# Four moves of order in a fused LoRA and expert kernel: first loads, first hidden store, last weight conversions, warming products

## The diff under test

Four things. The first piece of x goes out as SyncE's first load, and the first piece of the first layer's weights moves from SyncE to ScalarE's queue in its place. Of the warming matmuls 8 are left of 10. SyncE issues the store of sample 0's hidden rows (`store_turned_hidden`) ahead of its wait until all turned rows are stored; that wait now stands after it, ahead of the load of sample 0's residual rows. On ScalarE the conversion of the last down chunks for sample B - 2 (`last_down`) stands ahead of the result copy of sample B - 3 (`finish`).

```diff
-WARM = 10
+WARM = 8
...
-            load_l0(0)
-            load_l0(1)
-            for k in range(1, KD):
+            for k in range(KD):
                 sp.dma_start(xk(xg[0], k), xk(x_t[0], k)).then_inc(x_first[k], 16)
                 load_l0(k + 1)
             load_l0(KD + 1)
...
-                if start == 0:
-                    load_resid(0)
-                elif start != 1:
+                if start is None or start > 1:
 
                     sp.wait_ge(d_seeded, s - 1)
                     load_resid(s - 1)
                 store_turned_hidden(s, n)
+                if start == 0:
+                    sp.wait_ge(nat_stored, 16 * NQ * G)
+                    load_resid(0)
...
             store_turned(G - 1)
-            sp.wait_ge(nat_stored, 16 * NQ * G)
             for s in range(4):
                 step(s, s % 2, start=s)
...
-            act.dma_start(xk(xg[0], 0), xk(x_t[0], 0)).then_inc(x_first[0], 16)
+            act.dma_start(l0_raw[:, l0_piece(0)], l0_w[:, l0_piece(0)]).then_inc(l0_loaded[0], 16)
...
             tail_hidden_high(B - 2, 0, hid_t)
-            finish(B - 3, 1)
...
             last_down(B - 2)
+            finish(B - 3, 1)
             tail_hidden_high(B - 1, 1, last_hid_t)
```

## The program it belongs to

```python
# first layer: base weight plus a LoRA mix of 8 adapters of rank 16, and the residual
h    = einsum('btc,erc->bter', x, As)
x    = x + einsum('btc,oc->bto', x, W_base) + b_base + 2.0 * einsum('bter,eor,be->bto', h, Bs, cond_8)
# second layer: one of 8 experts per sample, gated, hidden width 1024, and the residual
e    = argmax(cond_8, axis=-1)
up   = einsum('bsd,bhd->bsh', x, W_up[e])   + b_up[e][:, None, :]
gate = einsum('bsd,bhd->bsh', x, W_gate[e]) + b_gate[e][:, None, :]
out  = x + einsum('bsh,bdh->bsd', silu(up) * gate, W_down[e]) + b_down[e][:, None, :]
```

## The kernel as it stood

| what | before |
|---|---|
| median of 3 runs (lowest, highest) | 682.62 us (682.57, 682.94) |
| profiled execution: its time, its span | 683.09 us, 681.4 us |
| TensorE matmul busy | 662.7 us, 97% of the span |
| VectorE busy, ScalarE busy | 366.5 us (54%), 299.3 us (44%) |
| DMA, mean over the span | 215 GB/s |

### Its profile

How to read it: one execution, slowest core, us unless ns; L and a number is a source line. 1 busy time by engine, 2 the same in 40 slices (tenths; PEclk the granted TensorE clock), 3 DMA queues, 4 the chain that set the end, 5 groups by cost and what they waited for, 6 DMA issues and landing times.

```text
span 681.4 us, 11224 instructions
## 1 busy us (share of the span) xinstructions
PE 662.7 (97%) x2890; PEld 544.7 (80%) x2890; DVE 366.5 (54%) x504; ACT 299.3 (44%) x433; POOL 54.0 (8%) x109
## 2 busy tenths in 40 slices
PE   8999999999499999999999999999999999999987
PEld 5888888888388888888888888888888887888865
DVE  3878886642236545545433736334748494636533
ACT  5233323331236445735434636335556673536522
POOL 0000000011001200120000210000313030100000
PEclk9999999999699999999999999999999999999998
DMA  7488888568746964796335786335889898833341
GB/s 278 127 254 269 291 253 259 180 198 277 219 139 228 301 212 175 226 317 195 115 115 181 248 291 185 108 108 188 291 260 378 280 366 296 295 108 108 92 136 50
DMA packets 78419, 146.49 MB, mean 215 GB/s; under 512 B 7105, under 2 KB 43074, under 8 KB 76482
## 3 DMA queue, kind: packets, MB, share of 16 engines
q1 hardware_dynamic: 58656, 82.60, 38.2%
q0 software_dynamic: 13888, 54.53, 23.8%
q10 hardware_dynamic: 5858, 9.20, 4.0%
HBM read 104.35 MB, written 41.94 MB: 215 GB/s over the span
## 4 chain that ended last, share of the span: by engine, by line
PE 91%; DMA 5%; DVE 1%; SPq 1%; ACT 1%; issue 0%; ACTq 0%
PE bank L954 31%; PE bank L955 30%; PE bank L956 30%; DMA nat_scratch<-turned 1%; DMA late<-hid_scratch 1%; DMA hid_scratch<-late 1%; DMA xg<-x_t 1%; DMA x_scratch<-xg 0%; DVE xg L792 0%; DMA early<-x_scratch 0%; SPq L252 0%; DVE w_lo L740 0%; DVE hid_split L848 0%; SPq L302 0%; ACT w_hi L545 0%
## 5 line engine op out<-in xcount | busy, mean ns | idle before, releaser
L496 ACT ACTIVATE bank<-bias 128x512 f32 (+1 forms) x128 | 76.6, 600 | 102.7 <-DVE hidden L834 78.0
L954 PE MATMUL bank<-w_hi,hid_split 128*128 128x512 f32 x240 | 94.8, 395 | 9.3 <-DVE hid_split L848 9.3
L954 PE MATMUL bank<-w_hi,x_split_even 128*128 128x512 f32 x256 | 99.6, 389 | 0.0
L955 PE MATMUL bank<-w_lo,x_split_even 128*128 128x512 f32 x256 | 99.6, 389 | 0.0
L954 PE MATMUL bank<-w_hi,x_split_odd 128*128 128x512 f32 x256 | 99.6, 389 | 0.0
L955 PE MATMUL bank<-w_lo,x_split_odd 128*128 128x512 f32 x256 | 99.6, 389 | 0.0
L956 PE MATMUL bank<-w_hi,x_split_odd 128*128 128x512 f32 x256 | 99.6, 389 | 0.0
L956 PE MATMUL bank<-w_hi,x_split_even 128*128 128x512 f32 x256 | 99.6, 389 | 0.0
L955 PE MATMUL bank<-w_lo,hid_split 128*128 128x512 f32 x240 | 94.5, 394 | 0.0
L956 PE MATMUL bank<-w_hi,hid_split 128*128 128x512 f32 x240 | 94.3, 393 | 0.0
L512 ACT ACTIVATE hid_split<-late 128x1024 fp32r<-128x1024 f32 x30 | 31.9, 1062 | 137.8 <-PE bank L956 82.0
(11 more groups left out here) (118 smaller groups left out, 886.6 us busy)
## 6 DMA issues: line engine op xcount, KB each, us to landing
raw<-l_w POOLq DMA_DIRECT2D x42, 512.0 KB, 5.6
raw_late<-l_w POOLq DMA_DIRECT2D x42, 512.0 KB, 9.2
late<-hid_scratch SPq DMA_DIRECT2D x124, 128.0 KB, 3.0
nat_scratch<-turned SPq DMA_DIRECT2D x32, 256.0 KB, 4.7
bias<-l_b POOLq DMA_DIRECT2D x8, 1024.0 KB, 6.1
row<-nat_scratch SPq DMA_DIRECT2D x32, 256.0 KB, 3.1
hid_scratch<-late SPq DMA_DIRECT2D x16, 512.0 KB, 3.8
hid_scratch<-late_odd SPq DMA_DIRECT2D x16, 512.0 KB, 3.4
```

The source lines that it names most:

```text
L496: nc.scalar.activation(q_ps[q][:, :], bias[:, bass.ds((run % 2) * BIAS + q * N, N)], ACT.Copy).then_inc(q_seeded, 1)
L954: nc.tensor.matmul(dst, still_hi, moving_hi, start=first and not onto, stop=False, skip_group_check=onto)
L955: nc.tensor.matmul(dst, still_hi, moving_lo, start=False, stop=False, skip_group_check=onto)
```

## A guess before measuring

TensorE, busy 97% of the span, was taken to bound the kernel through its waits and half-clock stretches. 682.6 − 8.5 (middle) − 5.0 (tail) − 1.2 (start) = 667.9 us; predicted 668.0, range 663.5 to 673.0.

## On the chip

Faster: a run takes 1.4% less time than it did.

| what | before | after |
|---|---|---|
| median (lowest to highest, 4 runs each) | 682.78 us (682.57 to 683.85) | 673.73 us (672.43 to 673.98) |
| profiled execution: its time, its span | 683.09 us, 681.4 us | 672.43 us, 670.8 us |
| wait on the split hidden rows, middle | 9.10 us | 5.08 us |
| wait at the last two down products | 3.45 us | 0.90 us |

The ratio is 0.9855, with a 95% interval of 0.9839 to 0.9871: 9.05 us less by the medians, where 668.0 us, 14.6 us less, were forecast. The forecast's range ended at 673.0 us: the median lies 0.7 us above that, and the ratio applied to the 682.62 us from which the forecast set out gives 672.7 us. The profiled execution is the fastest of the four of after, 1.3 us under their median, so its trace shows a little more gain than the median.

What follows compares the result with a forecast made beforehand.

Steps and rivals of the forecast that it cites:

- The middle: TensorE's wait on split hidden rows before its first down product: earlier hidden store gains 8.5 us, 6.8 wait, 1.7 clock.
- a gap in the transfers: From 156 to 160 us, DMA share only 0.30; the store goes there, so loads start near 160.5, 6 us earlier.
- About 2.3 us of the wait stays: Of TensorE's 9.1 us wait before the first down product, 2.3 stays because loads meet the full burst; 6.8 go.
- The second term: Slow clock after the middle's wait: some 2.5 us lost at 0.50, of which 1.7 us counted back.
- The tail: Last down products: converting the last down chunks before the result copy at 661.94 gains 5.0 us.
- the 1.5 us: Loss at the last down products from the clock falling to 0.66 after the 3.5 us wait, 17 products in 5 us.
- The start: First x copy: the piece, first in SyncE's queue, lands about 1.2 us sooner, with two warming products fewer; gains 1.2 us.
- strongest way to a slower kernel: Half clock through the first group, hidden loads crawling behind the burst, eat all gains: near 684 us; chance of slower 0.01.

Runs made afterwards that it cites:

- the middle alone: Only the hidden store moved ahead of the wait for the turned rows, against the kernel before: 677.04 us against 681.74, ratio 0.9937.
- the start alone: Only the order of the first loads and eight warming products changed, against the kernel before: 682.02 us against 681.99, ratio 0.9997.
- the change with the start put back: The changed kernel with ten warming products and the first x piece on ScalarE's queue again: 674.40 us, ratio 0.9882 against the kernel before.

## Looking back

### Why the forecast had the right side and too much of it

**The main cause.** The time fell by 9.05 us, and two of the four moves made most of that: SyncE's earlier hidden store gave 4.70 us when it was done alone, the earlier conversion of the last down weights 2.90. It fell short of the 14.6 us forecast above all because the largest wait was mended by half. That wait of TensorE, on the hidden rows of sample 0 before the first down product, was set by GpSimd's weight burst of 3 MB, which starts as these rows go out to DRAM and come back. With nothing but that burst held back until the hidden rows had landed, the kernel before took 671.45 us in place of 681.74, ratio 0.9858: as much as the whole change gave (0.9855). The change got part of this by another way: it sent the hidden store ahead of the burst. The loads that follow still met the burst, so the wait went from 9.10 to 5.08 us, not to nothing. With the burst held in the changed kernel as well, the wait disappeared and the time fell to 666.20 us.

**The middle, forecast 8.5 us (6.8 of wait, 1.7 of slow clock): half right.** The forecast read that the hidden store waits without need for the turned rows, and that a gap in the transfers stands open for it. The first was right: the store left 10.4 us earlier. Of the gap it used a part: its DMA share rose from 0.30 to 0.66, but the store had left before it, among other transfers, and flew 8.86 us in place of 6.94. With this move alone the kernel took 677.04 us in place of 681.74, 4.70 us. Two terms were mis-sized. "About 2.3 us of the wait stays": 5.08 us stayed. The forecast knew that the loads would meet the full burst, yet it took 6.8 us off the wait for loads that leave 6 us earlier, so it had them fly no longer than before. The loads went out even earlier than forecast, at 158.40 in place of 160.5, but the last one flew 11.91 us in place of 8.73: from 157.5 to 172 GpSimd's queue moved 3.30 MB and SyncE's 1.10 MB. The second term, 1.7 us back from a clock that would fall less, was 0.0 to 0.8 us: the 24 products after the wait took 8.39 us before, 8.38 with the middle alone and 7.61 in the change, against 5.44 in the changed kernel with the burst held, where no wait stood ahead of them. In the kernel before, the granted clock after the wait, from 179 to 185 us, was 0.50, the lower of its two levels, 1.2 GHz of 2.4. How long it stays low did not follow the wait: in the six traces with a wait of 5.0 to 9.7 us the shortest stretch, 7.10 us, came after a wait of 9.34 us, and 8.38 us came after 5.04.

The Trainium skill, page "DMA: Bandwidth & Descriptors", section "Issuing engines are not separate DMA queues", says that transfers run on the same 16 DMA engines and interleave, whichever engine started them. The traces agree: in the kernel before, holding the burst back on GpSimd's queue cut SyncE's store from 6.94 to 3.99 us and its last load from 8.73 to 3.68.

**The tail, forecast 5.0 us: right mechanism, wrong size.** The forecast was 3.5 us of wait and 1.5 us of slow clock. With the conversions ahead of the result copy alone, the kernel took 678.84 us in place of 681.74, 2.90 us. The wait of 3.45 us was removed and the conversions kept ahead of TensorE, as forecast. Two things were not counted. A wait of 0.9 to 1.0 us came up at the last down product, whose rows landed at 659.33: in the kernel after their store left at 651.32, as soon as VectorE had turned them, and flew 3.10 us, and the last of the loads that wait for it flew 3.58. And the 1.5 us stood for a slow clock that does not come with that wait every time: with the same 3.45 us wait, 5 us held 17 products at a granted clock of 0.66 and 0.68 in two traces (the kernel before, and the start alone), and 24 at 1.00 in two others (the hidden store moved alone, and the kernel before with the burst held). One trace had been read as the rule.

**The start, forecast 1.2 us: seen in the trace, not in the time.** The forecast counted on the first piece of x landing sooner at the head of SyncE's queue. The first base product came 1.30 us earlier in the profiled execution of the change, and 0.98 us with the start alone, but with the first loads and the warming products changed alone the kernel took 682.02 us against 681.99. The weight piece now second in SyncE's queue became the next limit, and of the 0.98 us only 0.34 were left after TensorE's wait in the middle (179.22 in place of 179.56). The 95% interval of the start alone leaves room for at most 1.0 us, so the forecast 1.2 is not reached. In the full change the start may add more: the change with the start put back measured 0.9882 of the kernel before, the whole change 0.9855. The intervals touch, so this was not settled.

**The sum.** Middle and tail alone gave 4.70 and 2.90 us, and together, with the start put back, 7.59: they add. The whole change gave 9.05 us by its own medians; the rest, some 1.5 us, is the start's or lies in the spread.

The forecast's strongest way to a slower kernel was that after eight warming products the clock stays at half through the first group and the hidden loads crawl behind the burst until the old time. It did not come: the granted clock was 1.00 over the first 12 us, and the wait on the hidden rows shrank.

### What to carry to other kernels

When an engine waits for a transfer, look at what else starts on the same event: holding back a burst that nobody needs for the next 40 us (in the kernel before it started at 159.5 us, and the next weights were first converted at 207.8 us) took 10.29 us off the kernel before, while reordering the queue that waited took 4.70 us. Sending a transfer earlier into a burst bought less here than its issue times say, since its flight grew (8.5 us earlier out, 3.2 us longer under way); price the landing, not the issue. And a stretch of slow clock that follows a wait is worth counting only if it shows in more than one execution; in the middle of this kernel it went only where the wait was under 1 us.

### What the runs showed of the hardware that was not expected

- The granted clock after a wait of TensorE depends on more than its length. After waits of 5.0 to 9.7 us it fell in all six traces that had one, and 24 products took 7.10 to 8.39 us in place of 5.44; after 3.45 us it fell in two of four traces. The two last down products, 48 matmuls from first to last start, took 12.39 and 12.34 us where it fell, 10.78 and 10.75 where it did not. The same 5 us of this stretch, first with the start changed alone, then with the hidden store moved alone (us; PE, PEld, DVE, ACT, POOL busy (x); PEclk, DMA share, GB/s):

```profile
664.00:669.00 5.00, 5.00 (x17) 3.92 (x17) 4.21 (x5) 1.59 (x2) 0.00 (x0) 0.68 0.00 0
662.00:667.00 5.00, 5.00 (x24) 4.11 (x23) 4.11 (x5) 1.63 (x3) 0.00 (x0) 1.00 0.00 0
```

- This is worth about 1.6 us, more than 0.2% of the kernel. The two traces in which it fell are those with a wait of over 9 us in the middle, the two others had 5.04 and 0.88 us there, so the traces alone do not show that executions of one kernel differ. The mean granted clock of every execution says that they do: with the burst held in the kernel before it was 1.000 once and 0.997 three times. In the 24 executions of the kernel before that were timed beside the experiments it was 0.992 in six, which took 680.68 to 681.49 us, and 0.987 to 0.990 in the others, which took 681.18 to 683.95. So the clock may make up part of the spread of one kernel; in which stretch it differed, a mean does not say.
- Beside a burst from GpSimd's queue SyncE's queue, with its loads and one store, moved a quarter of the bytes, 1.10 of 4.40 MB in 14.5 us, and the last 128 KB load of the hidden rows flew 11.91 us. In the kernel before with the burst held it flew 3.68 us.
